# A message-passing kernel: the first two groups of source rows are gathered from x itself and normalised after the gather

**Profile.** The page is one execution under the profiler, slowest core; times in us unless marked ns, Lnnn a source line. Parts: engine busy times, 40 slices in busy tenths (PEclk is TensorE's granted clock), DMA queues, the critical chain, the costliest instruction groups (busy, mean ns, idle before and its releaser), DMA issues.

```text
span 1104.6 us, 26821 instructions
## 1 busy us (share of the span) xinstructions
PE 918.8 (83%) x5791; PEld 417.9 (38%) x5791; DVE 961.8 (87%) x2538; ACT 737.6 (67%) x3059; POOL 786.8 (71%) x813
## 2 busy tenths in 40 slices
PE   5888888888788888888888888888888888888858
PEld 2333333333343333333333333333333333333338
DVE  7888998898898898889889888988898888898964
ACT  4576677667667766766776776677667667667740
POOL 2777777777777777777777777777777777777700
PEclk9999999999999999999999999999999999999988
DMA  4111111111111111111111111111111111111001
GB/s 95 16 20 20 17 19 18 18 17 19 18 17 19 19 18 18 19 19 16 19 19 17 18 19 19 17 18 19 18 18 19 18 17 19 18 17 19 16 4 19
DMA packets 69132, 21.74 MB, mean 20 GB/s; under 512 B 53806, under 2 KB 67104, under 8 KB 69104
## 3 DMA queue, kind: packets, MB, share of 16 engines
q0 software_dynamic: 25792, 13.26, 8.1%
q1 hardware_dynamic: 43312, 8.15, 4.1%
HBM read 20.52 MB, written 0.81 MB: 19 GB/s over the span
## 4 chain that ended last, share of the span: by engine, by line
POOL 66%; issue 25%; PE 3%; DVE 2%; DMA 1%; POOLq 1%; ACT 1%; DVEq 0%; SPq 0%; ACTq 0%
POOL h_src L364 66%; PE ps L549 2%; DMA h_table<-counts 0%; PE ps L470 0%; DMA h_src<-h_table,idx_sb 0%; DMA counts<-x 0%; POOLq L362 0%; ACT lhs L628 0%; PE ps L447 0%; POOLq L370 0%; POOLq L361 0%; POOLq L274 0%; ACT hot L611 0%; DVE hot L804 0%; DMA idx_sb<-src 0%
## 5 line engine op out<-in xcount | busy, mean ns | idle before, releaser
L364 POOL DMA_INDIRECT h_src<-h_table,idx_sb x806 | 785.9, 975 | 263.2 <-issue 241.4
L470 PE MATMUL ps<-work,hot 128*40 128x280 f32 x1616 | 244.7, 425 | 2.0 <-ACT hot L618 0.6
L447 PE MATMUL ps<-w_sb,y 64*128 64x256 f32 x1616 | 218.6, 392 | 0.0
L460 PE MATMUL ps<-hot 128*128 128x300 f16 x808 | 156.1, 295 | 70.6 <-ACT shared L640 69.2
L611 ACT ACTIVATE hot<-iota_w,cur 128x40 f32<-128x40 f32 x808 | 200.1, 329 | 0.0
L839 DVE TENSOR_TENSOR work<-ps,lhs 128x768 f32<-128x768 f32 x202 | 192.8, 955 | 0.9 <-PE ps L447 0.9
L846 DVE TENSOR_TENSOR work<-ps,lhs 128x768 f32<-128x768 f32 x202 | 191.6, 949 | 0.0
L628 ACT ACTIVATE lhs<-h_src,sh_sb 128x32 f32<-128x32 f32 x808 | 181.9, 307 | 0.0
L582 ACT ACTIVATE y<-ps,b_sb 128x256 f32<-128x256 f32 x202 | 84.8, 471 | 121.5 <-PE ps L403 121.5
L447 PEld LDWEIGHTS ps<-w_sb,y 64*128 64x128 f32 x1616 | 158.8, 194 | 16.7
L637 ACT CAST counts<-ps 128x275 f32 x404 | 161.2, 399 | 4.9 <-PE ps L460 3.4
(11 more groups left out here) (109 smaller groups left out, 809.6 us busy)
## 6 DMA issues: line engine op xcount, KB each, us to landing
h_src<-h_table,idx_sb POOLq DMA_INDIRECT x806
packed<-rad SPq DMA_DIRECT2D x101, 32.0 KB, 1.7
idx_sb<-src SPq DMA_DIRECT2D x101, 4.0 KB, 1.7
sh_sb<-sh SPq DMA_DIRECT2D x101, 16.0 KB
counts<-src SPq DMA_DIRECT2D x1, 404.0 KB, 3.3
counts<-dst SPq DMA_DIRECT2D x1, 404.0 KB, 4.3
counts<-first SPq DMA_DIRECT2D x1, 404.0 KB, 5.6
h_table<-counts SPq DMA_DIRECT2D x1, 400.0 KB, 5.5
```

The source lines that it names most:

```text
L364: nc.gpsimd.indirect_dma_start(h_src[:, slot, t, :], None, h_table, bass.IndirectOffsetOnAxis(ap=idx_sb[:, slot, t:t + 1], axis=0)).then_i ...
L447: m = nc.tensor.matmul(tpw_ps[:, half, t * NTP:(t + 1) * NTP], y2[q, slot % 2, edges:edges + P], w3_sb[q, :], start=False, stop=(k == 1))
L460: m = nc.tensor.matmul(cnt_ps[:, pair % 2, :], oh_a[:, half, t % TH, :], oh_k[:, half, t % TH, :], start=(t % 2 == 0), stop=(t % 2 == 1))
L470: m = nc.tensor.matmul(agg_ps[t % 2 * UPPER:t % 2 * UPPER + WG, :], oh_w[:, t, :], terms[:, t, :], start=(t < 2), stop=(t >= TG - 2))
```

**Starting point.**

| what | value |
|---|---|
| time, median of 3 (lowest to highest) | 1103.38 us (1102.65 to 1108.56) |
| the profiled execution's time | 1106.38 us |
| its span | 1104.6 us |
| mean granted TensorE clock | 0.968 |
| TensorE matmul busy | 918.8 us (83%) |
| VectorE busy | 961.8 us (87%) |
| ScalarE busy | 737.6 us (67%) |
| GpSimd busy | 786.8 us (71%) |
| chain that ended last: GpSimd's gathers | 66% |
| chain that ended last: issue | 25% |

**Task.**

```python
def _layernorm(x, axis=-1, eps=1e-05):
    m = jnp.mean(x, axis=axis, keepdims=True)
    v = jnp.var(x, axis=axis, keepdims=True)
    return (x - m) / jnp.sqrt(v + eps)

# x: (3125, 32); src, dst: (103125,), sorted by dst
h = jnp.maximum(_layernorm(x, axis=-1), 0.0)
# first layer, with h
x1 = silu(edge_radial @ W1 + b1)
x1 = silu(x1 @ W2 + b2)
tpw = x1 @ W3 + b3
hs = h[:, :MUL]
hv = h[:, MUL:].reshape(-1, MUL, 3)
hs_e = hs[src]
hv_e = hv[src]
...
agg = segment_sum(messages, dst) / sqrt(16)
x = x + h_self + agg
# second layer
h = jnp.maximum(_layernorm(x, axis=-1), 0.0)
x = x + mean over incoming edges of h[src]
```

**Modification.** Two groups (16 tiles) are gathered from x into part of `work`, which the preamble leaves unused. VectorE normalises these 16 tiles and writes them to the first two slots of `h_src`; ScalarE takes one more square root for them. The two index loads stand first in SyncE's order. Only the first gather into the third slot waits for `h_table`.

```diff
+RAW = 2
+RAW_VARIANCE, RAW_STEPS = 6, 12
...
+        raw = [work[:, k * RAW * TG * F:(k + 1) * RAW * TG * F].rearrange("p (t f) -> p t f", f=F) for k in range(3)]
+        raw_stat = work[:, 3 * RAW * TG * F:3 * RAW * TG * F + 4 * RAW * TG].rearrange("p (k t) -> p k t", k=4)
...
-                sp.dma_start(idx_sb[:, slot, :], src[:, bass.ds(g * TG, TG)]).then_inc(idx_landed[slot], 16)
+                if wait or g >= RAW:
+                    load_indices(g, slot)
...
+            for g in range(RAW):
+                load_indices(g, g)
             sp.wait_ge(preamble_step, 1)
...
-            pool.wait_ge(h_stored, 16)
-
-            def gather(slot, use, tiles):
+
+            def gather(slot, use, tiles, first_step):
                 pool.wait_ge(idx_landed[slot], 16 * use)
+                if first_step and slot == RAW:
+                    pool.wait_ge(h_stored, 16)
                 pool.sem_inc(gathers_start, 1)
                 for t in range(tiles):
+                    to, table = h_src[:, slot, t, :], h_table
+                    if first_step and slot < RAW:
+                        to, table = raw[0][:, slot * TG + t, :], x
                     nc.gpsimd.indirect_dma_start(
-                        h_src[:, slot, t, :], None, h_table,
+                        to, None, table,
                         bass.IndirectOffsetOnAxis(ap=idx_sb[:, slot, t:t + 1], axis=0)).then_inc(sources_landed[slot], 16)
...
+            act.wait_ge(raw_step, RAW_VARIANCE)
+            nc.scalar.activation(raw_stat[:, 1, :], raw_stat[:, 3, :], ACT.Sqrt).then_inc(root_ready, 1)
...
             def copy_scalars(g, slot, use, first_step):
 
-                act.wait_ge(sources_landed[slot], landed(g, use))
-                if not first_step:
+                if first_step:
+                    act.wait_ge(raw_step, RAW_STEPS)
+                else:
+                    act.wait_ge(sources_landed[slot], landed(g, use))
                     act.wait_ge(products_ready, 2 * g - 1)
...
             dve.wait_ge(verdict_ready, 1)
             nc.vector.tensor_scalar(dense_sb[:, :], ps[0:1, 7, 0:1], P - 0.5, None, ALU.is_ge).then_inc(dense_ready, 1)
+            n_raw = [0]
+
+            def follow(ins):
+                n_raw[0] += 1
+                ins.then_inc(raw_step, 1)
+                dve.wait_ge(raw_step, n_raw[0])
+            for g in range(RAW):
+                dve.wait_ge(sources_landed[g], landed(g, 1))
+            layer_norm(raw[0], h_src[:, 0:RAW, :, :].rearrange("p s t f -> p (s t) f"), raw[1], raw[2], raw_stat, follow, 2,
+                       0, RAW * TG, by_direction=True)
             dve.wait_ge(h_stored, 16)
```

More of the change, by code:

```diff
@@ L161, in build @@
         root_ready = sem("root_ready")
+        raw_step = sem("raw_step")
         edges_landed = sem("edges_landed")
@@ L282, in _, with load_indices @@
             full = BLOCKS - 1
+            def load_indices(g, slot):
+                sp.dma_start(idx_sb[:, slot, :], src[:, bass.ds(g * TG, TG)]).then_inc(idx_landed[slot], 16)
             def load(g, slot, wait):
@@ L371, in fetch_sources @@
                     pool.wait_ge(scaled_ready, g - 3)
-                gather(slot, use, TG - EMPTY if last else TG)
+                gather(slot, use, TG - EMPTY if last else TG, first_step)
             fetch_groups(pool, fetch_sources)
@@ L695, in link, with layer_norm @@
                 dve.wait_ge(preamble_step, n_init[0])
-            def layer_norm(of, to, xc, sq, step, root, b0, b1, by_direction=False):
+            def layer_norm(of, to, xc, sq, stat, step, root, b0, b1, by_direction=False):
                 def st(k):
@@ L732, in _ @@
             dve.wait_ge(x_landed, 32)
-            layer_norm(x_in, h_in, xc_in, sq_in, link, 1, 0, BLOCKS, by_direction=True)
+            layer_norm(x_in, h_in, xc_in, sq_in, stat, link, 1, 0, BLOCKS, by_direction=True)
             dve.wait_ge(weights_landed, 16 * 7)
@@ L1014, in _ @@
                 dve.wait_ge(x1_copied, k + 1)
-                layer_norm(x_1, h_1, xc_1, sq_1, then, k + 2, b0, b1)
+                layer_norm(x_1, h_1, xc_1, sq_1, stat, then, k + 3, b0, b1)
                 dve.sem_inc(h1_ready, 1)
```

**Estimate beforehand.** The prediction took VectorE as nearly full, with the gathers beside it at the same pace. Opening 7 us later less 3.5 us of waits gave about 3.5 us more: 1107 us, 8 times in 10 between 1100 and 1112.

**Effect.** About level: a run takes 0.33% more time than it did.

The changed kernel takes 1106.68 us (median of 20 runs, 1105.14 to 1108.32); the kernel before takes 1103.17 us beside it (20 runs, 1101.13 to 1108.56). The ratio is 1.0033 with a 95% interval of 1.0024 to 1.0041, so the change costs about 3.5 us. The two profiled executions are closer than that: 1106.18 us after and 1106.38 us before, the latter 3.2 us over its own median. They show where time went, and the medians say how much.

A forecast was written before the change was run, and what follows sets the result against it.

The forecast's parts named there:

- the gathers would move forward by about 17 us: At the start: first 16 gathers, taken from x, begin an estimated 2.5 us after the start instead of 19.41.
- VectorE is nearly full by itself: In the loop before: one gather wait of 0.3 us, 91.7 us of register reads, 6.8 us of waits for aggregating matmuls.
- the gathers run beside VectorE at the same pace: In the loop: an earlier gather line finds a VectorE that can't go faster.
- the loop opens 7 us later: Ahead of the loop: normalisation added between the verdict at 31.68 us and the clearing at 33.13 delays the opening 7 us.
- The six steps ahead of the root: VectorE's added normalisation before the loop: six steps on 512 elements, scaled from 0.99 us for 800, about 3.2 us.
- ScalarE's copies: Before the loop: copies ending at 34.42 us end some 0.4 us later, as x loads after two index loads.
- the root: ScalarE's square root before the loop: with a table load about 1.5 us after the copies, until 36.4 us.
- the steps behind it: VectorE after the root, before the loop: five short steps and four that write the result, 2.3 us more.
- about 3.5 us of VectorE's waits go: In the loop: perhaps half of VectorE's waits of 6.8 and 0.3 us came of late gathers and go.
- The way to a faster kernel that the prediction named: In the loop: VectorE, held to the gathers' pace, catches up during 101 groups, giving 1088 us; faster by over 0.5%: 0.14.

**Why the prediction was right.**

The main cause: VectorE sets the pace of the loop, and the change lets VectorE into the loop 6.0 us later; the 16 us that it gives GpSimd's gathers can't be used. Early gathers alone, without the normalisation, took 1098.78 us against 1101.96 before; the change with only the early start taken out took 1105.12 us, and the change itself beside it 1106.83.

- That the gathers would move forward by about 17 us: 16.0 us, as the first stands at 3.40 us (2.5 was the estimate) against 19.41. They end 13 us earlier, having waited 3.69 us for the indices of the fifth group on the way.
- That VectorE is nearly full by itself, although the chain of waits of before ran over GpSimd for 66%: right. VectorE had waited for a gather once, 0.3 us, and had 91.7 us of its idle time in register reads. After the change the chain is VectorE's, 42% against none of GpSimd's. The Trainium skill, "Perfetto Trace Analysis", section "Identifying the Most-Contended Engine", takes the engine with the highest occupancy as the one to improve first. Here that rule points at VectorE, 87% busy against 71% for GpSimd, and the early gathers bear out that it sets the pace; but a kernel in which two of VectorE's sums were shortened took 1147.32 us, so less work there did not help as such.
- That the gathers run beside VectorE at the same pace: right, and the prediction gave no reason. Over 88 groups both lines took 40.80 us for four groups before and 40.65 us after the change, equal to within 1 ns. By themselves 32 gathers of 0.944 us with 0.305 us between them would take 40.0 us (an estimate from the commonest gather). After the change the trace shows the line waiting for no engine, only for indices now and then (5.8 us in all), but one gather of each 32 starts within a comparison of VectorE and ends 0.82 us behind it:

```profile
336.79 0.78 DVE L834 TENSOR_TENSOR hot<-iota_k,key_table 128x1200 f16<-128x1200 f16 x1
...
337.00 1.38 POOL L379 DMA_INDIRECT h_src<-h_table,idx_sb  x1 [0.30 <-issue]
```

So VectorE holds the gathers to its own pace, although they run ahead; before, the gather in that place took 1.37 us in the mean. A chain made of gathers thus did not mean that the gathers set the time.

- That the loop opens 7 us later: 6.0 us, 39.13 against 33.13. The six steps ahead of the root took 3.28 us where 3.2 was forecast; the prediction calls them six on 512 elements, which scaled would be 3.8, but two of them work on 16. ScalarE's copies ended 0.04 us later and not 0.4, so the root was there at 36.0 us and not 36.4; the steps behind it took 2.1 us, not 2.3; and the register read behind the verdict, 1.45 us before, left only 0.93 us of idle time, as part of it now runs beside the normalisation.
- That about 3.5 us of VectorE's waits go: by the medians 6.0 - 3.5 = 2.5 us came back, and the early gathers alone gave 3.2 us. In the profiled executions the loop is 6.5 us shorter, 5.6 of them waits for the aggregating matmuls, in 13 places inside the loop before and none after. The profile of before lay 3.2 us over its median and so probably shows more of them than a usual run has.
- The split of that saving was not foreseen: it is not the gathers' early start that gives it. With the same added work and gathers that start at 19.36 us the waits are gone as well. A VectorE that opens 6 us later is 6 us further behind the gathers, and that has the same effect as earlier gathers. ScalarE, which waited 171.4 us in total for gathers before (row below), shows no such wait after the change, with early gathers or with late ones. That ScalarE's late start is what made the aggregating matmuls late is argued from the order of the work; that both waits vanish together is shown.

```profile
L625 ACT COPY lhs<-h_src 128x64 f32<-128x64 f32 x101 | 24.7, 244 | 172.0 <-DMA h_src<-h_table,idx_sb 171.4
```

- The way to a faster kernel that the prediction named, VectorE held to the pace of the gathers and 17 us coming through, did not happen; without the added work 3.2 us came through, not 16. It is a matter of VectorE's load, though: in a kernel with shortened sums, where VectorE waits 44.3 us for gathers, the same change took 1139.11 us against 1147.32.

The total was thus right, 3.5 us, from two terms that were each about 1 us too large, 7 and 3.5 for 6.0 and 2.5. The mechanism was forecast; that the two errors cancel to the tenth is luck.

**What to carry to other kernels.**

When the chain of waits runs over one engine, look whether a second one runs at the same pace with hardly a wait of its own: moving the first forward then gives back only the second's few waits, here 3 us of 16. Two lines whose pace is equal to the nanosecond are probably tied together; find out which of them loses time to the other before you speed one up. Price what the move adds on the second engine in full, since it stands in the total about one for one. Two savings that remove the same waits don't add: early gathers alone saved 3.2 us, and saved nothing once VectorE started later.

**What the runs showed of the hardware that was not expected.**

GpSimd's gathers and VectorE's instructions hold each other up. In the kernel before, from the fourth group on, the 370 gathers that start while VectorE is idle or reads one input from PSUM took 0.94 us in the mean and at most 0.96. Those that start within the comparison of L804 or the addition of L861, both with two inputs from SBUF, took 1.07 us (114 gathers) and 1.02 us (96) in the mean. All 71 gathers of 1.0 us or more end 0.81 to 0.82 us after the end of a VectorE instruction with two inputs from SBUF. Not every such instruction delays a gather: the 164 that start within the short addition of L877 (25 elements) took 0.94 us.

With two of VectorE's sums shortened, 300 gathers take 1.0 us or more, and each ends 0.80 to 0.84 us after such an instruction. What the gathers from the fourth group on take beyond 0.944 us adds up to 64.4 us in place of 21.1, and these 43.3 us are nearly all of the 45 us by which that kernel is slower. So VectorE's shortened groups put more gathers into the wrong moment.

It also goes the other way. At the loop's turn of the changed kernel, in its timeline, and in that of the changed kernel with the early start alone taken out:

```profile
132.47 0.94 POOL L379 DMA_INDIRECT h_src<-h_table,idx_sb  x1 [0.30 <-issue]
...
133.00 0.42 DVE L826 CAST cur<-place_table 128x8 f32 x1 [1.31 <-issue]
```
```profile
132.10 0.94 POOL L377 DMA_INDIRECT h_src<-h_table,idx_sb  x1 [0.30 <-issue]
...
132.61 0.17 DVE L822 CAST cur<-place_table 128x8 f32 x1 [1.32 <-issue]
```

The cast of 8 elements starts within a gather in both. In the changed kernel it takes 0.42 us and ends with the gather, at 133.42 and 133.41 us; 18 of its 101 casts last 0.39 to 0.42 us, and each ends within 0.01 us of a gather's end. With late gathers one cast is about as long, 0.38 us. The group at the turn of the loop takes 10.57 us in place of 10.51: 24 turns of 0.06 us are 1.4 of the 1.7 us by which the early start made the change slower.

What tells the two apart is how far into the gather the cast starts, 0.53 us against 0.51. In the eight traces together 497 of these casts start up to 0.513 us after a gather's start, and none takes over 0.20 us. Of the 95 that start 0.516 us or more after it, 92 last until the gather's end, within 0.01 us; the other three start in its last 0.15 us and outlast it. So the 1.7 us hang on some 0.02 us in how the two lines happen to lie: with early gathers and no normalisation, no cast lasted 0.38 us.

The Trainium skill, "SBUF — State Buffer", section "Who interferes with whom", says that VectorE and GpSimd share a pair of ports, that a cast can take the pair, that an instruction of VectorE with two SBUF inputs contends with one of GpSimd that reads SBUF, and that whoever comes second waits. The long casts and the long gathers agree with it. The casts of 0.17 us in a gather's first 0.51 us show that a gather does not bar them for the whole time that the profile gives it, and the long gathers speak against the section's inference that a `tensor_tensor` does not stall a DMA of GpSimd's.
